# High and low parts of the first expert's weights, made in turn by ScalarE

### What is the reference?

```python
D = _pairwise_euclidean(small, large)          # context against layernorm(x), 512 x 512, 4 times
R = _dtw_cost(D)
i_idx, j_idx, valid = _backtrack(R, T_small, T_large)
expanded = zeros.at[j_idx].add(small[i_idx] * valid)
...
x = x + tanh(g_xattn[0]) * expanded
h = layernorm(x)
scores = sigmoid(h @ gate_w.T)
topk_score, topk_ids = top_k(scores.T, 256)    # for each of 16 experts
eo = silu(h[topk_ids] @ gw + gb) * (h[topk_ids] @ up_w + up_b)
out = scatter_add((eo @ down_w + down_b) * topk_score)
x = x + tanh(g_ffn[0]) * (out + shared_expert(h))
```

### What does the change do?

ScalarE makes three high parts, and from the third on two low parts behind each high part; the low parts of the last two follow at the end. The tanh and the table of the reciprocal square root come after all low parts, where they stood between the high and the low parts. TensorE's program, the banks and the loads are as they were.

```diff
             act.wait_ge(w_in, 48)
-            for k, i in HIGHS:
+
+            def lows(m):
+                for n in range(2 * m, 2 * m + 2):
+                    k, i = LOWS[n]
+                    act.wait_ge(part_done, n + 1)
+                    nc.scalar.activation(SOURCES[k][2][:, low(i)], bank[n % len(bank)][:, :], ACT.Copy).then_inc(part_low, 1)
+
+            for m, (k, i) in enumerate(HIGHS):
                 if k == 1 and i == 0:
                     act.wait_ge(c_in, 16)
                 nc.scalar.activation(SOURCES[k][1][:, high(i)], SOURCES[k][0][:, high(i)], ACT.Copy).then_inc(part_high, 1)
+                if m >= 2:
+                    lows(m - 2)
+            for m in range(len(HIGHS) - 2, len(HIGHS)):
+                lows(m)
             act.wait_ge(g_in, 32)
             nc.scalar.activation(h["tg"][:, :], h["g"][:, :], ACT.Tanh)
             nc.scalar.activation(h["warm"][:, :], h["ident"][:, 0:2], ACT.Abs_reciprocal_sqrt, bias=1.0)
-            for n, (k, i) in enumerate(LOWS):
-                act.wait_ge(part_done, n + 1)
-                nc.scalar.activation(SOURCES[k][2][:, low(i)], bank[n % len(bank)][:, :], ACT.Copy).then_inc(part_low, 1)
```

### Where does the old version spend its time?

The page is one execution under the profiler, slowest core; times in us unless marked ns, Lnnn a source line. Parts: engine busy times, 40 slices in busy tenths (PEclk is TensorE's granted clock), DMA queues, the critical chain, the costliest instruction groups (busy, mean ns, idle before and its releaser), DMA issues. The chain is left out here.

```text
span 750.8 us, 10983 instructions
## 1 busy us (share of the span) xinstructions
PE 611.3 (81%) x3533; PEld 467.1 (62%) x3533; DVE 610.9 (81%) x2418; ACT 353.3 (47%) x570; POOL 115.7 (15%) x112
## 2 busy tenths in 40 slices
PE   5598877557577017887999899999999999999994
PEld 3373433222222003575566558999999999999994
DVE  7589999999998989795777734888888888888882
ACT  5652553413323027656100013776776666767661
POOL 3000000000000000100000012333333333334321
PEclk9988999967879558999999999999999999999998
DMA  7332324052000072101600005666666666666411
GB/s 276 65 49 62 52 49 64 3 93 31 8 5 0 0 281 92 41 17 66 222 28 29 15 29 217 211 215 211 205 204 205 205 210 219 230 227 230 121 22 22
DMA packets 65992, 85.06 MB, mean 113 GB/s; under 512 B 42670, under 2 KB 55086, under 8 KB 59406
## 3 DMA queue, kind: packets, MB, share of 16 engines
q1 hardware_dynamic: 59790, 75.70, 31.7%
q0 software_dynamic: 6144, 8.65, 5.9%
HBM read 70.63 MB, written 13.71 MB: 112 GB/s over the span
## 5 line engine op out<-in xcount | busy, mean ns | idle before, releaser
L1480 PE MATMUL gps<-xgT,wt 128*128 128x256 f32 x768 | 113.0, 283 | 1.7 <-PEq L1122 1.7
L1480 PE MATMUL ups<-xgT,wt 128*128 128x256 f32 x768 | 113.0, 283 | 0.0
L1480 PEld LDWEIGHTS gps<-xgT,wt 128*128 128x128 f32 x768 | 101.2, 192 | 2.0 <-issue 2.0
L1480 PEld LDWEIGHTS ups<-xgT,wt 128*128 128x128 f32 x768 | 101.3, 192 | 0.0
L1534 ACT ACTIVATE silE<-gps,bT 128x256 f32<-128x256 f32 x128 | 60.8, 475 | 81.3 <-PE gps L1480 80.7
L1487 PE MATMUL ops<-wt,hidE 128*128 128x256 f32 x768 | 98.2, 284 | 0.0
L1487 PEld LDWEIGHTS ops<-wt,hidE 128*128 128x128 f32 x768 | 93.9, 190 | 0.1
L1574 DVE SCALAR_TENSOR_TENSOR hidden_full<-ups,bT,silE 128x256 f32<-128x256 f32 x128 | 61.7, 482 | 29.9 <-PE ups L1480 22.1
L472 DVE TENSOR_TENSOR_SCAN rows<-upper,entry_ring,dist 128x33 f32<-128x33 f32 x286 | 79.8, 279 | 6.6 <-DMA dist<-distances 1.5
L1455 POOL DMA_INDIRECT out_x<-sout,ids x32 | 56.0, 1751 | 177.2 <-DVE sout L1594 172.3
L1113 POOL DMA_INDIRECT xg<-token_rows,ids x32 | 47.4, 1482 | 151.0 <-issue 133.5
(11 more groups left out here) (294 smaller groups left out, 1044.3 us busy)
## 6 DMA issues: line engine op xcount, KB each, us to landing
wn<-w_experts SPq DMA_DIRECT2D x27, 1024.0 KB, 7.2
raw<-w_experts SPq DMA_DIRECT2D x21, 1024.0 KB, 7.3
distances<-root SPq DMA_DIRECT2D x32, 128.0 KB, 2.4
dist<-distances SPq DMA_DIRECT2D x16, 256.0 KB, 4.7
X<-x SPq DMA_DIRECT2D x4, 512.0 KB, 6.7
C<-in_C SPq DMA_DIRECT2D x1, 2048.0 KB, 13.8
token_rows<-wn SPq DMA_DIRECT2D x1, 2048.0 KB, 8.1
out_x<-sout SPq DMA_DIRECT2D x8, 256.0 KB, 2.1
```

Of the source, the lines that this page charges most:

```text
L1480: last = nc.tensor.matmul(ps[n % turn][:, :], wt[k][:, w, at:at + P], xgT[k][:, x, kc * CAP:(kc + 1) * CAP], start=(kc == 0 and i == 0), s ...
```

### How long did it take before?

| | before |
|---|---|
| time, median of 3 runs | 754.73 us (752.97 to 757.51) |
| the profiled execution's own time | 752.55 us |
| its span in the profile | 750.8 us |
| TensorE matmul busy | 611.3 us, 81% |
| VectorE busy | 610.9 us, 81% |
| ScalarE busy | 353.3 us, 47% |
| GpSimd busy | 115.7 us, 15% |
| mean granted TensorE clock | 0.928 |

### What did the forecast say?

The prediction took the path-tracing stage as bound by ScalarE, ending 2.33 us after VectorE's serial chain, and by VectorE after the change. 754.73 - 2.33, with up to 0.5 back, gives 752.6 us, range 749.9 to 755.2.

### Did it help?

The edit hardly moved the run time (-0.36%).

| | before | after |
|---|---|---|
| time, median of 12 runs each | 755.30 us (752.73 to 759.08) | 752.43 us (748.99 to 755.37) |
| ratio, 95% interval | | 0.9964 (0.9948 to 0.9981) |
| the profiled execution's own time | 752.55 us | 752.39 us |
| its span | 750.8 us | 750.6 us |
| mean granted TensorE clock | 0.928 | 0.920 |

The change makes the kernel faster by 0.36%, which is 2.7 us of 755.3 (1.4 to 3.9 by the interval).

The account below looks back on a forecast made before the run.

Parts of the forecast that it names:

- The mechanism: In the path-tracing stage: low parts two high parts behind remove TensorE's hole; VectorE instead of ScalarE ends the stage, 2.3 us earlier.
- The stage waits 2.33 us for ScalarE, and will wait for VectorE: Path-tracing stage: VectorE ends at 308.34 us, ScalarE at 310.67; after the change VectorE ends the stage, 2.3 us earlier.
- TensorE, freed of its hole of 4.94 us, ends near 303.5 us and ScalarE near 307: Path-tracing stage: TensorE goes on without idling for the first low part; last copy near 304 us, ScalarE about 307 with tables.
- TensorE's price of 1.09 us for a low part: Path-tracing stage: each low part costs TensorE 1.09 us at full clock, from the distance of the last copies.
- The 2.17 us of ScalarE for a high part and two low parts: Path-tracing stage: ScalarE needs 0.97 + 2 x 0.60 = 2.17 us, against TensorE's 2.18, so it keeps up.
- The low clock at the start: Path-tracing stage: TensorE starts as before and needs about 4 us at the low clock, then goes on without the hole.
- The tables can stand at the end, since VectorE is still busy: End of the path-tracing stage: tables, 2.9 us, push ScalarE to about 307 us, still before VectorE's 308.34.
- About 0.5 us comes back through TensorE's clock: Next stage's start: TensorE idles some 4.7 us before it; a low clock there costs perhaps 0.5 us on the path.
- The way to slower: the low clock stays on into the gathers: Next stage's dense gathers: doubling several us of matmul ends near 758.5 us; chance of slower by over 0.5%: 0.10.

### Why was the prediction right?

The main cause: in the kernel before, the stage that traces the path ended with ScalarE, 2.33 us after VectorE's serial chain, and with high and low parts made in turn ScalarE ends 1.18 us before it. From the stage's start, VectorE's end stayed at 41.10 us, ScalarE's moved from 43.43 to 39.92 us, and the next stage began at 41.40 instead of 43.73 us. In eight kernels with different orders and ends, the next stage began 0.30 us after the later of the two. The measured time fell by 0.36% (interval 0.19% to 0.52%), or about 2.7 us of 755.3. Up to the first ScalarE instruction of the next stage the two traces account for 1.92 of these; the other 0.8 us is inside the interval and has no cause shown.

The forecast was 754.73 us, the median of three runs, less 2.33 and plus up to 0.5, which gives 752.6 us. The mechanism held; that the time itself came within 0.2 us of the 752.43 measured was partly luck. The kernel before has a median of 755.30 us over twelve runs, and the fall was larger than the forecast one of 2.1 us: the two differences nearly cancelled.

Point by point:

- *The stage waits 2.33 us for ScalarE, and will wait for VectorE.* Held. The first half is shown from the other side too: when the old order was kept and only its last four low parts left out, with the zeros filled in by ScalarE, the stage was 41.40 us, the same as after the change, though TensorE's hole of 5.96 us and its low clock were still in it. When the changed kernel got 3 us more of ScalarE at the end, ScalarE ended 0.59 us behind VectorE and the stage grew by 0.58 us.
- *TensorE, freed of its hole of 4.94 us, ends near 303.5 us and ScalarE near 307, on the clock of the trace before.* Held: that is 36.3 and 39.8 us from the stage's start, and they end at 36.27 and 39.92 us. ScalarE's last copy ends 6.52 us earlier, 4.94 of it the hole itself and most of the rest the half clock that followed it; the tables then take 3.01 us. TensorE's price of 1.09 us for a low part was right. The 2.17 us of ScalarE for a high part and two low parts was too high: between 290 and 295 us it was busy for 4.57 of 5 us, about 1.99 of each 2.18 us in which TensorE makes two low parts, so it kept step with room to spare. The low clock at the start was put at about 4 us and lasted 5.6, against 5.1 before; with the same turns and more work for ScalarE at the end it lasted 2.9, and the last low part ended 1.27 us sooner. An agreement within 0.1 us therefore has some luck in it.
- *The tables can stand at the end, since VectorE is still busy.* Held, but they had no need to. With the parts in turn and the tables ahead of the last four low parts, the stage was 41.38 us and the ratio 0.9967. With the tables last and the old order, ScalarE ended 2.67 us after VectorE, the stage was 44.07 us and the ratio 1.0003. The turns carry the gain, the tables' place none of it. Each of the two table loads takes 1.28 us, and the function starts 1.30 us after the load does (306.01 to 307.31), the load 0.01 us after the copy ahead of it ended. The Trainium skill, page "ScalarE: Activation LUTs", section "What ACT_TABLE_LOAD costs", puts a switch at about 2.66 us, a load of 1.283 and a drain of 1.38; the load agrees, but no such drain shows in this trace, and the measurement decides.
- *About 0.5 us comes back through TensorE's clock.* Held: 0.41 us. TensorE was idle for 5.13 us, its clock from 310 to 314 us was 0.57 of full, and ScalarE's first instruction of the next stage came 1.11 us after the first matmul instead of 0.70. (It was judged from 2.99 us of matmul in the next stage's "first 5 us"; that window, 310 to 315 us, holds only 4.03 us of the stage.) With twenty matmuls that nobody reads put into the gap the clock stayed at 1.00 and it came after 0.69.
- *The way to slower: the low clock stays on into the gathers.* It didn't in the changed kernel, which is back at 1.00 from 314 us. Even where it did, it cost little: with the tables last and the old order the clock of 314 to 320 us was 0.52, and the gathering stage took 0.43 us longer from ScalarE's first instruction to its end than after the change (40.83 against 40.40). With the parts in turn and the tables ahead of the last four low parts, the clock was 0.50 until 316 us and that stretch took 40.37 us. The several us that this rival needed are not there. With the tables last and the old order everything behind that first instruction took 2.0 us longer than after the change (441.0 against 439.0); the other 1.6 us lie in the routing stage and behind it, where the clock fell near 356 us.

What the prediction left out is the size of what other stages do by themselves. The stage started anywhere from 267.2 to 271.2 us in the eight profiles, with the same code ahead of it. What follows it took 437.4 to 441.2 us, in step with where TensorE's clock fell in the routing stage. A change of 2 us is read from the stage; a single total would not show it.

### What carries over to other kernels?

Where a stage ends for all engines together, write down each engine's end, counted from the stage's start, before anything is moved: what the change can win is the distance from the last end to the second last, 2.33 us here, however long the hole is that one takes away (4.94 us). A producer and a copier with few buffers between them should take turns from the start. In this kernel work that only delayed the copier (the two tables) did no harm while the four banks were there to be filled, starved the producer when it came ahead of the first low part, and stood in the tail when it came last in the old order. A tail shortened beyond the second engine's end only gives the other engines time to go idle, and here 5.13 us of idle TensorE cost 0.4 us at the start of the next stage.

### What did the runs show of the hardware?

- Beside a memset by GpSimd of 2,048 fp32 columns (268.38 to 270.18 us), a VectorE scale-and-add on 128x287 fp16 took 1.56 us (268.71 to 270.27 us) instead of 0.36. GpSimd's help was not free to this serial VectorE chain. The Trainium skill, page "GPSIMD Engine Reference", section "1. Specifications", says that GpSimd's SBUF interfaces are shared with VectorE, and that they contend with VectorE instructions in a 2-port mode or with two SBUF inputs. The trace agrees with contention at these numbers; that this instruction was in such a mode no run here shows.
- TensorE's clock fell to its 1.2 GHz level after as little as 3.02 us of idle time, and not at once: it was still at 1.00 in the microsecond in which TensorE began again, and 0.67 and 0.50 in the next two, with TensorE fully busy. In another kernel a fall followed 2.26 us of idle time: TensorE began again at full clock, and the clock fell within the next 2 us.
- When TensorE began in the stage that traces the path, after 34 us of idle time, the low clock lasted from 2.8 to 5.6 us of busy TensorE, in kernels whose TensorE work at that place is the same. In the routing stage a fall near 356 us and a fall near 428 us each come and go between kernels with the same code there, and the time from ScalarE's first instruction of the gathering stage to the end goes with them, from 437.4 to 441.2 us.
